# Gathered sums with zero-padded octet weights as the loaded operand, and 128 rows for every 64- or 65-row product

## The edit

A sum is now of a whole tile and head (two halves). VectorE spreads the weights of one sum at a time, TensorE turns them, and ScalarE copies them into `octet_w`, where each octet has 32 columns of which 24 are zero. Those 32 columns are loaded as weights, and the 128 columns of the gathered rows are streamed; four octets accumulate in each group of 32 partitions, so that the sums come out token by token, in `KV`. The keys are turned back in `ffn_attention`. The operands of the products with 64 or 65 rows get 128 rows, the rest of them zeros; the scores of the two attentions keep their 64 rows. The constants that this needs are set at the start, and the loads of ScalarE's queue wait for them.

```diff
+        Wq = sb("Wq", [128, HE])
...
+        W1 = sb("W1", [128, NEXP, F])
...
+        xT_front = sb("xT_front", [128, T])
...
-        wblk = sb("wblk", [128, NT, HG * TP])
+        octet_w = sb("octet_w", [128, 2, 4, 4 * (32 + OCT)])
...
+        X = sb("X", [128, HD // 2, 2, T])
+        KV = sb("KV", [TP, 2, NT, HG * E])
...
+        def octet(half, k):
+
+            return 4 * (k % 4) + 2 * half + k // 4
...
+            for padded in (Wq, Wk, Wv, Wpk, Wq2, Wqkv, Wproj, Wgate, W1, xT_front, xT_back):
+                made(pool.memset((padded[:, :, :].rearrange("p e f -> p (e f)") if padded is W1 else padded[:, :]), 0.0))
...
-            def half_sum(n):
...
-                for k in range(8):
-                    first = (half * 8 + k) * OCT
-                    n_toks = min(OCT, TP - first)
-                    ins = pe.matmul(b[:, k * OCT:k * OCT + n_toks], rows[:, got % RING, k, :],
-                                    wblk[:, tile, h * TP + first:h * TP + first + n_toks], start=True, stop=True)
...
+            def turn_weights(n):
+                need("spread_ready")
                 b = bank("act")
+                weights_at.append(full("act", pe.transpose(
+                    b[:, 0:128], spread_w[:, n % 2, :, :].rearrange("p r k -> p (r k)"), ident[:, :])))
+
+            def gathered_sum(n):
+                if n == 0:
+                    turn_weights(0)
+                if n + 1 < SUMS:
+                    turn_weights(n + 1)
+                drained(weights_at[-1 if n + 1 == SUMS else -2])
+                b = bank("act")
+                for half in range(2):
...
+                    wait(landed[got % RING], arrived)
+                    for k in range(8):
+                        o = octet(half, k)
+                        p = 32 * (o // 4)
+                        ins = pe.matmul(b[p:p + 32, 0:2 * E], octet_w[:, n % 2, o // 4, 32 * (o % 4):32 * (o % 4 + 1)],
+                                        rows[:, got % RING, k, :],
+                                        start=(o % 4 == 0), stop=(o % 4 == 3))
+                    ins.then_inc(sems["rows_used"], 1)
...
-                    full("act", pe.matmul(bank("act")[:, 0:T], w[0:k, g * 128:(g + 1) * 128], src[0:k, :],
+                    full("act", pe.matmul(bank("act")[:, 0:T], w[:, g * 128:(g + 1) * 128], src[:, :],
                                           start=True, stop=True))
...
+                for g in range(HG // 2):
+                    b = bank("act")
+                    for i in range(NT):
+                        ins = pe.transpose(b[:, columns(i)], KV[:, 0, i, g * 128:(g + 1) * 128], ident[0:TP, 0:TP])
+                    full("act", ins)
...
+            def turn_weights(n):
+                copy_out(octet_w[:, n % 2, :, :].rearrange("p c (d n) -> p c d n", d=4)[:, :, :, 0:OCT],
+                         take()[:, 0:128].rearrange("p (c d r) -> p c d r", c=4, d=4))
...
+                copy_out(KV[:, :, tile, h * E:(h + 1) * E], next_bank()[0:TP, 0:2 * E].rearrange("p (s e) -> p s e", s=2))
...
+            def spread_weights(n):
...
+                dve.tensor_tensor(spread_w[0:TP, n % 2, :, :],
+                                  weight[:, tile, h, :].unsqueeze(1).broadcast_to([TP, OCT, TOPK]),
+                                  oct_row[:, :].unsqueeze(2).broadcast_to([TP, OCT, TOPK]),
+                                  ALU.mult).then_inc(sems["spread_ready"], 1)
```

More of the change, by code:

```diff
@@ L36 @@
 HALVES = 2 * NT * HG
+SUMS = NT * HG
 RING = 4
@@ L67, in plan @@
         chunks = mid * STEPS * s // slots
-        halves = mid * HALVES * s // slots
+        sums = mid * SUMS * s // slots
         pieces = keyed * NT * PIECES * min(s, last) // last
@@ L71, in plan @@
             turned = (pieces + PIECES - TURN_PIECE - 1) // PIECES
[L72 to L75, removed]
+            sums = max(sums, turned * HG)
+        sums = max(sums, done[1])
+        out.append((chunks - done[0], sums - done[1], pieces - done[2]))
+        done = [chunks, sums, pieces]
     return out
@@ L133, in build @@
         chan = sb("chan", [C, 4])
-        Wq = sb("Wq", [C + 1, HE])
-        Wk = sb("Wk", [C + 1, HE])
-        Wv = sb("Wv", [C + 1, HE])
+        Wq = sb("Wq", [128, HE])
+        Wk = sb("Wk", [128, HE])
+        Wv = sb("Wv", [128, HE])
         Wu = sb("Wu", [128, PAIRS, C])
         Bu = sb("Bu", [C + 1, C])
-        Wpk = sb("Wpk", [C, GROUPS * NKEYS])
-        Wq2 = sb("Wq2", [C, HE])
+        Wpk = sb("Wpk", [128, GROUPS * NKEYS])
+        Wq2 = sb("Wq2", [128, HE])
         Wo = sb("Wo", [128, PAIRS, C])
[L142 to L145, removed]
+        Wqkv = sb("Wqkv", [128, 3 * C])
+        Wproj = sb("Wproj", [128, C])
+        Wgate = sb("Wgate", [128, NEXP])
+        W1 = sb("W1", [128, NEXP, F])
         W2 = sb("W2", [F, NEXP, C])
@@ L166, in build @@
         xn_moe = sb("xn_moe", [TP, NT, C])
-        xT = sb("xT", [C + 1, T])
-        xT_front = sb("xT_front", [C, T])
+        xT = sb("xT", [128, T])
+        xT_front = sb("xT_front", [128, T])
         xT_mid = sb("xT_mid", [C, T])
-        xT_back = sb("xT_back", [C, T])
-        xT_moe = sb("xT_moe", [C + 1, T])
+        xT_back = sb("xT_back", [128, T])
+        xT_moe = sb("xT_moe", [128, T])
         conv = xT[0:C, :]
@@ L206, in build @@
         esum = sb("esum", [TP, H])
-        weight = sb("weight", [TP, HG, TOPK])
-        spread_w = sb("spread_w", [TP, HG, OCT, TOPK])
+        weight = sb("weight", [TP, NT, HG, TOPK])
+        spread_w = sb("spread_w", [128, 2, OCT, TOPK])
         spread_i = sb("spread_i", [TP, HG, OCT, TOPK], F16)
@@ L287, in build @@
         block = ctx.enter_context(nc.Block())
-        N_CONST, N_DVE_CONST = 18, 25
-        base_at, opened_at, exp_at, scale_at, rows_at, unit_at = [], [], [], [], [], []
+        N_CONST, N_DVE_CONST = 31, 27
+        base_at, opened_at, exp_at, scale_at, rows_at, weights_at, unit_at = [], [], [], [], [], [], []
         act_drained = sems["act_drained"]
@@ L320, in build @@
         late_loads = [
-                 (Wq2[:, :], wq2),
+                 (Wq2[0:C, :], wq2),
                  (Wo[:, :, :], wo.rearrange("(g p) c -> p g c", p=128)),
@@ L399, in _ @@
             made(pool.memset(xpad[:, :], 0.0))
+            made(pool.memset(octet_w[:, :, :, :].rearrange("p s c n -> p (s c n)"), 0.0))
+            made(pool.memset(spread_w[:, :, :, :].rearrange("p s r k -> p (s r k)"), 0.0))
             made(pool.memset(phi_coef[:, :], D1 / T))
@@ L434, in gather @@
                     for k in range(8):
-                        at = h * TOPK + half * 8 + k
+                        at = h * TOPK + octet(half, k)
                         pool.indirect_dma_start(
@@ L455, in begin @@
                 base_at.append(base["act_drained"])
-                at.update(slot=0, chunk=0, half=0, piece=0, plan=plan(*flags))
+                at.update(slot=0, chunk=0, sum=0, piece=0, plan=plan(*flags))
             def bank(which):
@@ L568, in chunk @@
                 chunk_rows(c)
-            def half_sum(n):
[L571 to L576, removed]
-                b = bank("act")
-                for k in range(8):
-                    first = (half * 8 + k) * OCT
-                    n_toks = min(OCT, TP - first)
-                    ins = pe.matmul(b[:, k * OCT:k * OCT + n_toks], rows[:, got % RING, k, :],
-                                    wblk[:, tile, h * TP + first:h * TP + first + n_toks], start=True, stop=True)
-                ins.then_inc(sems["rows_used"], 1)
-                t.raised("rows_used")
+            def turn_weights(n):
+                need("spread_ready")
+                b = bank("act")
+                weights_at.append(full("act", pe.transpose(
[8 more added lines that the diff above has]
+                for half in range(2):
+                    got = t.n.get("rows_used", 0)
+                    arrived = 16 * 8 * (got // RING + 1)
+                    if t.turn is not None:
+                        arrived = t.turn * (16 * 8 * HALVES // RING) + arrived
+                    wait(landed[got % RING], arrived)
[6 more added lines that the diff above has]
+                    ins.then_inc(sems["rows_used"], 1)
+                    t.raised("rows_used")
                 t.raised("act_drained")
@@ L594, in turn_keys @@
                 rows_at.append(full("act", ins))
[L595 to L600, removed]
             def fill():
-                chunks, halves, pieces = at["plan"][at["slot"]]
+                chunks, sums, pieces = at["plan"][at["slot"]]
                 at["slot"] += 1
@@ L607, in fill @@
                     at["chunk"] += 1
-                for _ in range(halves):
-                    half_sum(at["half"])
-                    at["half"] += 1
+                for _ in range(sums):
+                    gathered_sum(at["sum"])
+                    at["sum"] += 1
                 for _ in range(pieces):
@@ L682, in attention0 @@
                 drained()
```

(100 more changed lines are left out.)

11 lines of the change are left out of this document (4 added, 7 removed).

## What the kernel has to compute

```python
kv_scores, indices = _pk(x, Wq_pk, pk_keys)          # 16 of 4096 rows for each token and head
ind = indices + offsets[None, None, :, None]
k = jnp.einsum('bnhk,bnhkd->bnhd', kv_scores, keys_table[ind])
v = jnp.einsum('bnhk,bnhkd->bnhd', kv_scores, values_table[ind])
sim = jnp.einsum('bihd,bjhd->bhij', q, k)            # causal softmax attention follows
out = jnp.einsum('bhij,bjhd->bhid', attn, v)
```

## The kernel as it stood

| what | value |
|---|---|
| median time | 8664.76 us |
| time of the profiled execution | 8661.73 us |
| its span | 8660.0 us |
| mean granted TensorE clock | 0.635 of 2.4 GHz |
| TensorE matmul, weight load | 7133.0 us (82%), 5140.9 us (59%) |
| VectorE, ScalarE, GpSimd | 3951.3 us (46%), 2261.9 us (26%), 4470.8 us (52%) |
| chain of waits | TensorE 65%, VectorE 19%, issue 7%, GpSimd 4%, ScalarE 2% |

### Its profile

The page is one execution under the profiler, slowest core; times in us unless marked ns, Lnnn a source line. Parts: engine busy times, 40 slices in busy tenths (PEclk is TensorE's granted clock), DMA queues, the critical chain, the costliest instruction groups (busy, mean ns, idle before and its releaser), DMA issues.

```text
span 8660.0 us, 116599 instructions
## 1 busy us (share of the span) xinstructions
PE 7133.0 (82%) x29568; PEld 5140.9 (59%) x29568; DVE 3951.3 (46%) x17834; ACT 2261.9 (26%) x5818; POOL 4470.8 (52%) x4630
## 2 busy tenths in 40 slices
PE   5669888797888979888798888978889798887877
PEld 3446656565665656666566565655656566565655
DVE  4644444444454444454444444443544444545212
ACT  1213223232322323223232232323223232231312
POOL 0276465454554645556354654545546455565750
PEclk9966666565665656666566665656656566666665
DMA  0022111121111211112121111111112111121220
GB/s 18 19 62 53 41 51 44 39 52 37 50 49 41 52 36 48 48 46 53 34 52 41 52 44 40 51 37 50 50 41 51 35 48 47 45 52 45 64 53 7
DMA packets 235471, 385.09 MB, mean 44 GB/s; under 512 B 92561, under 2 KB 159698, under 8 KB 234773
## 3 DMA queue, kind: packets, MB, share of 16 engines
q0 software_dynamic: 147456, 302.28, 13.7%
q1 hardware_dynamic: 83022, 72.79, 3.0%
q10 hardware_dynamic: 4296, 1.74, 0.1%
HBM read 374.95 MB, written 1.54 MB: 43 GB/s over the span
## 4 chain that ended last, share of the span: by engine, by line
PE 65%; DVE 19%; issue 7%; POOL 4%; ACT 2%; DVEq 0%; DMA 0%; ACTq 0%; POOLq 0%
PE act_bank L581 14%; PE acc_bank L555 7%; PE act_bank L627 7%; PE dve_bank L646 4%; POOL rows L436 4%; PE act_bank L791 4%; PE dve_bank L803 3%; PE act_bank L637 3%; PE act_bank L674 3%; PE act_bank L525 2%; PE act_bank L526 2%; PE d_bank L535 2%; PE act_bank L713 2%; PE act_bank L629 2%; DVE Wt L1138 2%
## 5 line engine op out<-in xcount | busy, mean ns | idle before, releaser
L436 POOL DMA_INDIRECT rows<-in_kv_table,index x4608 | 4465.8, 969 | 3987.9 <-PE act_bank L581 2468.9
L581 PEld LDWEIGHTS act_bank<-wblk,rows 128*128 128x128 f32 x9216 | 1618.5, 268 | 456.1 <-issue 442.8
L581 PE MATMUL act_bank<-wblk,rows 128*128 128x8 f32 (+1 forms) x9216 | 1559.1, 307 | 210.1 <-DMA rows<-in_kv_table,index 138.9
L1138 DVE SCALAR_TENSOR_TENSOR Wt<-d_bank,expS 128x375 f32<-128x375 f32 x1024 | 559.9, 547 | 1606.7 <-PE d_bank L535 1395.9
L555 PE MATMUL acc_bank<-Wt,table 128*128 128x375 f32 x2048 | 1262.7, 713 | 24.7 <-DVE X L1148 13.9
L1416 DVE TENSOR_REDUCE negmax<-act_bank 125x1 f32<-125x125 f32 (+2 forms) x768 | 317.4, 413 | 1508.3 <-PE act_bank L629 1488.0
L627 PE MATMUL act_bank<-QKT 64*125 64x125 f32 (+2 forms) x1536 | 748.9, 580 | 95.3 <-ACT probs L953 61.9
L953 ACT ACTIVATE probs<-act_bank,negmax 125x125 f32<-125x125 f32 (+2 forms) x768 | 360.5, 469 | 1688.5 <-DVE negmax L1416 1621.0
L871 ACT ACTIVATE expS<-act_bank 128x375 f32<-128x375 f32 x1024 | 492.8, 483 | 641.9 <-PE act_bank L526 630.6
L555 PEld LDWEIGHTS acc_bank<-Wt,table 128*128 128x128 f32 x2048 | 554.7, 285 | 168.9 <-issue 148.3
L646 PEld LDWEIGHTS dve_bank<-Vbuf,probsT 125*125 125x125 f32 x3072 | 597.0, 272 | 10.3 <-issue 5.4
(11 more groups left out here) (263 smaller groups left out, 8679.7 us busy)
## 6 DMA issues: line engine op xcount, KB each, us to landing
rows<-in_kv_table,index POOLq DMA_INDIRECT x4608
table<-in_dense_table SPq DMA_DIRECT2D x516, 128.0 KB
xpad<-in_x SPq DMA_DIRECT2D x16, 187.5 KB, 3.3
out<-outb SPq DMA_DIRECT2D x16, 93.8 KB
W<-in_w ACTq DMA_DIRECT2D x2, 512.0 KB
Wq<-in_wq ACTq DMA_DIRECT2D x1, 128.0 KB
Wk<-in_wk ACTq DMA_DIRECT2D x1, 128.0 KB
Wv<-in_wv ACTq DMA_DIRECT2D x1, 128.0 KB
```

The lines of the kernel that those rows point to most:

```text
L436: pool.indirect_dma_start(rows[:, n % RING, k, :], None, kv_table, bass.IndirectOffsetOnAxis(index[:, tile, at:at + 1], 0)).then_inc(lande ...
L581: ins = pe.matmul(b[:, k * OCT:k * OCT + n_toks], rows[:, got % RING, k, :], wblk[:, tile, h * TP + first:h * TP + first + n_toks], start= ...
L1138: dve.scalar_tensor_tensor(Wt[:, c % W_RING, :], d_bank[c % D_BANKS][:, 0:T], TOPK + 0.5, expS[:, c % E_RING, :], ALU.is_gt, ALU.mult).the ...
```

## On the chip

The edit saved 10.7% of the run time.

The kernel takes 7743.14 us (median of four, 7725.06 to 7748.94), 917 us less than before (8659.99 us, now the median of four); the ratio is 0.8935, with a 95% interval of 0.8913 to 0.8956. The forecast was 7550 us, between 7000 and 8200.

A forecast was written before the change was run, and what follows sets the result against it. TensorE was taken to bound the kernel, with about 5630 us of the chain of waits. 8665 us less 1050 for a higher clock plus 50 for waits gave about 7660, put at 7550 us for column-group overlap; range 7000 to 8200.

The forecast's parts named there:

- the forecast's own sum: TensorE's chain of waits: 5630 us, worth 3730 us at the high clock, take 4580 us at the new mix, 1050 us less.
- Its last step: Whole kernel: some overlap of column groups was put at 7550 us instead of about 7660 us.
- TensorE bounds the kernel: Where the change acts: TensorE busy 82% of the span, 65% of the chain of waits, about 5630 us, mean clock 0.635.
- The 128-column streams set about the pace that the 128-column loads set: Gathered sums on TensorE: streaming 128 columns behind 32-column loads keeps about the old load pace; sums by themselves gain nothing.
- several column groups at once are a bonus: Gathered sums on TensorE: four column groups of the array running at once would be a bonus, not counted.
- The clock comes to 0.80: TensorE: fewer 8-column streams and 64- or 65-row products bring the mean clock near 0.80, low level 40% of the time.
- Some 50 us go back to waits: TensorE's waits for ScalarE and for rows: some 50 us more, as a sum needs two landed halves.
- the gathers' 4466 us stay below the span: Gathers of rows: their own 4466 us in all were expected to stay below the kernel's span.
- The strongest way to a slower kernel: Sums: clock stays 0.635, streams stop hiding loads, 50 ns more for each of 9216 passes, 9120 us; slower had chance 0.10.

## Review

### Why the prediction came near, and where it missed

The forecast was 7550 us, and the kernel took 7743 us, within the range of 7000 to 8200 us. Its mechanism was a higher clock of TensorE, and the higher clock is the main cause of the gain, as far as the runs show it. The kernel before, with its sums streaming 128 columns instead of 8 and with every load left as it was, took 7854 us, 807 us less, at a granted clock of 0.803 in place of 0.635. Padding the 64- and 65-row products with zeros, alone, gave 432 us at 0.667. How the 917 us of the changed kernel divide between the clock and the sums' shorter passes was not separated. TensorE's busy time fell by 1118 us in the line of the sums and by 814 us in all other work.

That the number came so near is in part luck. The forecast took 1050 us off TensorE's part of the chain of waits and gave 50 us back to waits; TensorE's busy time fell by 1932 us, and its waits grew by 993 us. The two misses, 882 us and 943 us, nearly cancel. With the measured clock of 0.723 in place of the forecast 0.80, the forecast's own sum, which scales TensorE's 5630 us by the shares of time at the two levels, gives about 8100 us; it expected nothing from shorter sums, and the line of the sums fell by 1118 us. Its last step, from 7660 to 7550 us for some overlap of column groups, was not worked out from anything.

- *TensorE bounds the kernel, with 65% of the chain of waits, about 5630 us.* True before. It did not stay so: after the change TensorE has 41% of the chain, about 3170 us of 7723 us, much less than the 4580 us forecast.
- *The 128-column streams set about the pace that the 128-column loads set, and several column groups at once are a bonus.* The pace was right for 128-column loads: half a sum took 1.84 us at the high clock with 8 columns streamed and 2.02 us with 128. It missed for the new sums: their line fell from 1559 to 441 us. At the high clock a whole sum takes 1.08 us where two halves took 3.68 us, because products that go to different column groups in turn run at once; with four products in a row sent to one group it takes 2.43 us, and the line 990 us. That kernel took 7748 us, the same time as the changed one: the clock (0.771) and a shorter wait for rows gave back what the longer sums cost. The Trainium skill, TensorE: Matmul & The Clock Gate, Part 3 (Packing small matmuls — row/col tiling), says that matmuls in different tiles of the array run concurrently, and has 2.38 times for three column tiles. The runs agree, with 2.43/1.08 = 2.25 times for four column groups.
- *The clock comes to 0.80.* The direction was right and the size was off: 0.723. In one stretch TensorE waited 9.20 us for gathered rows, the clock fell from 1.00 to 0.50, and the work that followed without a gap ran at 0.50 for some 12 us. The waits for rows seem to be part of what holds it down: with half of the gathers left out, and 631 us less of this wait, it was 0.759. They are not all of it, as that is still below 0.80. Among sums that stream 128 columns the longer ones went with the higher clock: 0.771 with the sums in one column group, 0.803 with the wide streams in the kernel before. These two kernels also waited less for rows (524 and 371 us, against 744), so that the sums' length is the reason is not shown.
- *Some 50 us go back to waits, and the gathers' 4466 us stay below the span.* This is the step that failed most. TensorE's waits grew by 993 us (1513 to 2506 us), 605 us of it for gathered rows (139 to 744 us), and leaving out half of the gathers took 754 us off the changed kernel. The mistake was to set GpSimd's total against the span. GpSimd needs about 20 us for the sixteen gathers of a sum, and the plan deals sums by slots of the loop and not by time. Three stretches of 20 us of the changed kernel show it, the first in an attention, the second in the Taylor attention, the third where one sum after another waits for its rows (busy time of TensorE, its weight loads, VectorE, ScalarE and GpSimd, granted clock, DMA share, GB/s):

```profile
3600.00:3620.00 20.00, 16.18 (x104) 9.97 (x102) 14.17 (x31) 6.23 (x21) 15.29 (x16) 0.91 0.25 64
...
3700.00:3720.00 20.00, 16.51 (x106) 15.68 (x106) 4.86 (x20) 3.97 (x7) 5.05 (x5) 0.59 0.08 21
...
3940.00:3960.00 20.00, 3.21 (x40) 2.04 (x40) 0.00 (x0) 0.49 (x2) 15.12 (x17) 0.50 0.21 53
```

  In the first, GpSimd issues 16 gathers in 20 us, one behind the other (0.94 us each and 0.30 us between them); in the second it issues 5 and then stands still until a sum frees its rows. In the third it issues 17, and TensorE is busy for 3.21 us of the 20. The idle time of the second kind, part of the 1497 us in which GpSimd still waits for the sums, doesn't help the third. Dealing the same sums a few slots earlier changed nothing (7747 us); dealing them by time was not tried.
- *The strongest way to a slower kernel, a clock that zero rows and 32-column weights leave where it was, with each stream no longer hiding its load.* It did not come: zero rows alone raised the clock to 0.667, and the sums got shorter and not longer.

What each part is worth depends on the other: padding alone 432 us, octets alone 737 us, both 917 us. The gathers begin to hold the end, as the 754 us show that came back with half of them left out. Left open is what short sums would be worth without the higher clock; no run had them at the old one.

### What to carry to other kernels

Read the granted clock beside the busy share: a fully busy TensorE can be running at half speed, and then the shape of a small product, rather than its count of passes, can slow the work around it more than the product itself (here wider streams took 1196 us off the other work of TensorE and 155 us off their own line). Test that with an edit that adds work, such as streaming more columns behind the same loads. When the engine on the chain is to become much faster, compare the next engine with it stretch by stretch and at its own pace (here 20 us of issues for each sum), not by its total against the span.

### What the runs showed of the hardware that was not expected

More streamed columns made the kernel faster: 8 to 128 columns for each of 9216 passes, 8661 to 7854 us, with the clock at 0.803. Rows that hold only zeros moved the clock: a pass of the key scores took 1066 ns with 64 rows and 703 ns with 128, in a kernel where nothing else was changed but such padding. It did not do so everywhere: a pass of the queries' product from `xT_back`, padded alike, took 842 ns before the change and 835 ns after it.

A line of passes without a gap was no guarantee of the high clock: before the change twelve passes of 64 rows ran for 10.57 us back to back, and the granted clock in them was 0.50. The Trainium skill, TensorE: Matmul & The Clock Gate, What's actually happening, says that the gate is set by how busy the engine has been recently. By the busy time of the profile the measurement here differs: in a stretch of 3.40 us within these passes TensorE was busy for all of it, at 0.50, and adding rows of zeros to such products was enough to change their pace.
